# First attention of a fused decoder: own tracks for projections, outputs and gates, scores in two row groups, resident biases, an eight-deep weight ring

## The edit

- The projections of the first attention, its output with the first norm, and the gates become three tracks of their own; `q_m` and `kT` get a second buffer.
- Scores are made for a pair of sequences: the mask matmuls come first, then four matmuls that contract over 64 partitions (heads 0 to 7 or 8 to 15) with 256 columns, each half of the heads into a bank of its own. The softmax step `att_shift` takes one bank; `k_x` holds half as many columns.
- The output biases of both sparse stages stay in SBUF (`b_out`), and VectorE adds them block by block, by an expert number that it loads to a register.
- Stage 6's weight ring is eight blocks deep and shares its memory (`early`) with `k_x`, `v_x` and `probsT`.
- The merged order is written anew for all engines.

```diff
-RING = {"stage": {3: 2, 6: 3}, "stage_b": {3: 2, 6: 4}}
+RING = {3: 2, 6: 8}
...
+def projections(g):
+    return [(kind, g) for kind in ("att_in", "set_up", "att_k", "att_q", "att_v") if g == 0 or kind != "set_up"] + [
+        ("w_split", g, k) for k in range(PIECES) if g == 0]
...
 def dense(g):
-    out = norm(g, 0) + [("gates", g), ("up", g, 0)]
+    out = [("up", g, 0)]
...
-            [x for p in parts for x in staging(p, 6)])
+            [x for p in parts for x in staging(p, 6)], [x for g in range(GROUPS) for x in projections(g)],
+            [x for g in range(GROUPS) for x in [("att_out", g)] + norm(g, 0)],
+            [(kind, g) for g in range(GROUPS) for kind in ("ctx_tok", "ctx_in", "gates")])
...
+        n_k, n_v, n_p, n_w = 4 * (PAIRS // 2) * S, SEQS * TILES * QUAD, SLOTS * TILES * P, RING[6] * STAGED[6]
+        early = sb("early", [P, max(n_w, n_k + n_v + n_p)])
+        staged = {3: sb("staged3", [P, RING[3], wide[3], STAGED[3]]),
+                  6: early[:, 0:n_w].rearrange("p (r o c) -> p r o c", o=1, c=STAGED[6])}
+        b_out = {st: sb(f"b_out{st}", [P, E * D]) for st in (3, 6)}
...
-        q_m = sb("q_m", [P, SEQS, 2, S])
-        kT = sb("kT", [P, SEQS, S])
-        k_x = sb("k_x", [P, 2, 2, PAIRS, S])
+        q_m = sb("q_m", [P, 2, SEQS, 2, S])
+        kT = sb("kT", [P, 2, SEQS, S])
+        k_x = early[:, 0:n_k].rearrange("p (r b a k) -> p r b a k", r=2, b=2, k=S)
...
-                    past = units_before[p, st] + k - RING[kind][st]
+                    past = units_before[p, st] + k - RING[st]
                     if past >= 0:
                         n = order.hid[ups[st][past]]
                         sp.wait_ge(hid_done[n % 2], n // 2 + 1)
+                    elif st == 6:
+                        m = order.mix["down", GROUPS - 1, E - 1]
+                        sp.wait_ge(mix_full[m % 2], m // 2 + 1)
...
+            for st in (3, 6):
+                act.dma_start(b_out[st][:].rearrange("p (e c) -> p e c", e=E),
+                              t[f"b_out{st}"].rearrange("e p c -> p e c")).then_inc(b_out_in, 16)
...
+                    if js[0] % 4 == 0:
+                        dve.load(regs[st], expert_of[p, st][0:1, js[0]:js[0] + 4])
...
-                    ins = dve.tensor_tensor(rows_y[st][:, n % 2, at:at + len(js)],
-                                            mix[:, m % 2, 0:len(js) * D].rearrange("p (j d) -> p j d", d=D),
-                                            staged_b[st][:, k, 0:len(js)], ALU.add)
+                    for i, j in enumerate(js):
+                        e = dve.snap(regs[st][j % 4], min_val=0, max_val=E - 1)
+                        ins = dve.tensor_tensor(rows_y[st][:, n % 2, j % 4], mix[:, m % 2, i * D:(i + 1) * D],
+                                                b_out[st][:, bass.ds(e * D, D)], ALU.add)
...
                 elif kind == "att_scores":
-                    bank = take(u)
+                    halves = [take(u), take(u + 1)]
+                    for bank in halves:
+                        pe.matmul(bank, identb, causal, start=True, stop=False)
...
-                    pe.matmul(bank, q_m[:, b].rearrange("p a q -> p (a q)"),
-                              k_x[:, b // 2 % 2, b % 2].rearrange("p a k -> p (a k)"), start=True,
-                              stop=False).then_inc(scores_read, 1)
-                    pe.matmul(bank, identb, causal, start=False, stop=True).then_inc(light_full[bank_of[u]], 1)
+                    pe.wait_ge(k_x_done, order.count("D", ("att_keys", g, b)))
+                    for j in range(2):
+                        for h, bank in enumerate(halves):
+                            heads = slice(S * h, S * h + S)
+                            ins = pe.matmul(bank[:, j * G // 2:(j + 1) * G // 2],
+                                            q_m[heads, g % 2, 2 * b + j].rearrange("p a q -> p (a q)"),
+                                            k_x[heads, b % 2, j].rearrange("p a k -> p (a k)"), start=False, stop=(j == 1))
+                            if j == 1:
+                                ins.then_inc(light_full[bank_of[u + h]], 1)
```

More of the change, by code:

```diff
@@ L45 @@
 STAGED = {st: CHUNKS[st] * P + CHUNKS[st] for st in (3, 6)}
-RING = {"stage": {3: 2, 6: 3}, "stage_b": {3: 2, 6: 4}}
-ATT_PACK = [("ident", P, P), ("parity", P, 2), ("pair_mask", P, PAIRS), ("vmask", P, D), ("outmask", P, 2),
+RING = {3: 2, 6: 8}
+ATT_PACK = [("ident", P, P), ("parity", P, 2), ("pair_mask", P, PAIRS // 2), ("vmask", P, D), ("outmask", P, 2),
             ("mean_w", P, P), ("iota", P, E), ("eps", P, 1), ("w_attn", P, 3 * D),
@@ L76, in attention @@
 def attention():
-    out = [("att_in", 0), ("set_up", 0), ("att_k", 0), ("att_q", 0), ("ctx_tok", 0), ("ctx_in", 0), ("att_v", 0), ("att_keys", 0, 0),
-           ("att_keys", 0, 1)]
-    n_all = GROUPS * SEQS
+    out, n_all = [("att_keys", 0, 0), ("att_keys", 0, 1)], GROUPS * SEQS
     for n in range(n_all + 3):
@@ L83, in attention @@
         if n < n_all:
-            if b == 0 and g:
-                out.append(("att_q", g))
-            out.append(("att_scores", g, b))
+            if b % 2 == 0:
+                out.append(("att_scores", g, b // 2))
+            out.append(("att_shift", g, b))
         if n % 2 == 0 and 2 <= n < n_all - 2:
-            if b == SEQS - 2:
-                out.append(("att_k", g + 1))
             out.append(("att_keys", (n + 2) // SEQS, (n + 2) % SEQS // 2))
@@ L122, in staging @@
 def staging(p, st):
-    return [(kind, p, st, j) for js in units(p, st) for kind in RING for j in js]
+    return [("stage", p, st, j) for j in range(BLOCKS[p])]
 def blocks(p, st):
@@ L194, in work @@
     return WORK[step[0]] + ("G" if step[0] == "ln_turn" and step[2] == 3 else "")
-SIGNS = "ABCDEFGHIJKLMNOPQRSTUVWXYZabcdefghijklmnopqrstuvwxyz0123456789"
+SIGNS = "ABCDEFGHIJKLMNOPQRSTUVWXYZabcdefghijklmnopqrstuvwxyz0123456789!#$%&()*+,-./:;<=>?@"
 MERGED = (
[L200 to L221, removed]
@@ new lines @@
+    "334634343C4C5ACBC4AA6(BBA4C%46*C3B6BC4A46(ABBA6B)3C4CAB3BCA4CAABBBACCBBACACABBBACCBBACAC(ABBBACCBBACC8(B3!B!",
+    "39%564*3!34(A9)AB4CACB8BC9A!ACFGABFBCBAGCFCBBACAF(BBBAG(HAFCFCBBCAGAHFCFHBBAGABCFCBFBHGACFCFHBG8BF!!F9HGF!93",
+    "H53846F9!AHABMFLCG3MBACFLCFBCGKHA4ALBABBACFGCFCBBACAFHBBB3GF4FHGAACFCBFBCGACAFHBBBAHACFGCKCFBBC8MBA%BF!*!G39",
+    "(!)3F59H4AAHB8CF9!BACABFCGAC3HB3BMFB4F46(LAGMACLFCBKFCBLGCAA(BAHBBHAFCGFCBCBAACKFMBBBAHGAFCCB%BFC*GC8(BA!)3B",
+    "!395F4!3H9AHAB4FCGAC8BFCB9CAA!B3BH6FB(4AGA(FCCB%FBC*CAA(BFBH)BAHGMAFLCGFCBCFBGCAAMBABHBACFLCFBCBGACK8LHBB3!!",
@@ new lines @@
+    "K953F46!AM9ABHKFMGFFCNxG8xFxCBx9CxAxFBx!xCGAAHB3BHBF4(FGNFH(FHFHGM3F4FLGMFHLNAGKCFLCBKCAFBCGAMABFBBHAHACFTTG",
+    "CFCBBACAPHB%BF*(QB)TAGACPFQCCBxPBxFCQxxGT8HBP!P!QPAx9RFQxBx!xPT9HTP(Q8PF9xQ!xGFxRx(TPTHPQPRFxQxxPxHTPTQMPFxQ",
+    "RxLxG3xMTLT5PPQPRFxQxGxFTPHPQPRFQGTFPHPQFRGTPARATBACFCBXKBHFLGCKFCMBFGAHABABACFcBFHBGWFFWGFHVWFHV3H%64*MUL(M",
+    "U)YWLW34bVKLKCMWKMVV34CAxxNxUCxxV(xUxVAxBUbBBA(aVbUCaCABWBACVNZCUVAbBBbABaACC%BB*CAC8NbBB!aU!Zda(9Z!a9Za8Z9!",
+    "aXFXWG3TTWZVF5GPWAQbVTPPAQFQxCcBxxa)ACxUTBCPVPQCUBxPRBxZQAxWFxBTaTGZHPVbPQPAxQRxPBxWTPQWTxPAxQxRxAxFWTTFVbGF",
@@ new lines @@
+    "WaCVPbQUCFaxWxWUxBZxYBCaAVZGWAbVVHBUBHV(PBPUQAXRVPBPCTQTPUaxRQxAVTbxUBPWPVCPQUR8VTQU!PWPQFWVRFGWTPHVRF!TUF9H",
+    "VG!UcFW9FHVGeW8Fg9F!HFXGHFMGFbLFGbFaHFbGHFahMFHLFWGZZWFdVbFGWHVFHGUhbFaWWFGHFVbFWaHKV2H22aJ2LZh22a2Z2KaZMaZM",
+    "LbMaLZcaKZLcbUnKYVnbUVMUVaUbKVMaUZXaZWxNxbVjxxkUxjVnajbxkxbUxk2j2jbjkjlWa2jkjb2NkWajnllVZkWZbjdV2bjjalnkbUjl",
+    "V2jaUljWakZk2TZTaj2cjlaVZkWnjaZkPbjQ2aPTlnZQPjaxjQxkTZlxbxP2jQbjkxjxla2jkbxPxla2PRjQZTaPTkZQnPbxjxjxkRxePa2g",
+    "jQTTPkPQ2PQxbhPxlRnPxQTjRPjlQTjkjl2jkPl2PQjRPkhjnRTjTkjl2jknjl2jkjl2jkjl2kjnjkXjl2jknjl2jkjl2jkjl2kjjkjl2hjn",
@@ new lines @@
+    "kjl2jkWj2jkjl2klWjjVkWjlV2jnjlckUUk2WjYW2jVllWnnVnVUVUrjVkUnjVbUkj2jkbj2jalWkjbVj2lajlUXVZrkUbk2bZjdnajWkj2W",
+    "jkjV2bklljnqa2jjaljklZqk2anqZjcaZpkqjqa2jpjlWnjlkrsZkj2bjal2jkjlVZ2aUkZpnbjVjkbj2jalnkbjlUk2qja2jljqkjqZk2aj",
+    "nlWpjjkslZnk2jbjp2VjklWja2ljbkqje2lkgpjnjksjj2klhnjl2jkjl2jkjl2kjjkjlnj2kjl2jkhjl2jkjl2kjjkjl2jnkjl2jklj2lnn",
+    "nrjkjnjkkj2jl2jkjl2jkrjl2kjnjqkj2jkljqn2jkljlp2jkjl2kjnjkjl2qjknj2jlkqjlp2qjjklrsk2pjnjkjl2jknjl2jkjl2jkjlkj",
+    "jkjlqnjkjjlkqjlpqjjklskpjqjkjlpnjjlkskjljlnrrqqpqqqppsqps",
@@ L233, in merged_work @@
     return out
-LIGHT_USES = {"att_in": 1, "att_k": 1, "att_q": 1, "att_v": 2, "ctx_in": 1, "ctx_l": 1, "ctx_kv": 2, "att_scores": 1,
+LIGHT_USES = {"att_in": 1, "att_k": 1, "att_q": 1, "att_v": 2, "ctx_in": 1, "ctx_l": 1, "ctx_kv": 2, "att_scores": 2,
               "att_turn": 1, "att_values": 1, "att_out": 1, "ln_turn": 1, "router": 1, "route": 1, "rows_turn": 1,
@@ L249, in given_back @@
 def given_back(e, step):
+    if step[0] == "att_shift":
+        return (("att_scores", step[1], step[2] // 2), 1) if e == "D" else (None, 0)
     if step[0] in ("att_heads", "ln_split"):
[L252 to L255, removed]
```

(117 more changed lines are left out.)

10 lines of the change are left out of this document (removed), and 3 rows, old and new, of the table WORK.

## The computation

```python
x = layernorm(x + attn(x, W_attn, b_attn, W_proj, b_proj))   # causal, 16 heads of 8
x = layernorm(x + dense(x))    # all 8 experts (128 -> 256 -> 128, relu), weighted by a gate from ctx and tokens
x = layernorm(x + moe(x))      # top 2 of 8 experts, 128 -> 128 -> 128, with biases
x = layernorm(x + cummean(x))  # uniform causal attention: the mean of the tokens so far
x = layernorm(x + xattn(x, ctx))  # one head, bias on q, k, v
x = layernorm(x + moe(x))      # top 2 of 8 experts, 128 -> 512 -> 128, softmax of the two, with biases
```

## The kernel as it stood

| | |
|---|---|
| Time, median of 3 | 866.86 us (864.83 to 870.96) |
| Profiled execution | 867.52 us, span 865.7 us, mean granted TensorE clock 0.943 |
| TensorE (PE) busy | 731.2 us, 84% |
| VectorE (DVE) busy | 538.5 us, 62% |
| ScalarE (ACT) busy | 475.7 us, 55% |
| GpSimd (POOL) busy | 387.7 us, 45% |
| DMA | 98.45 MB, mean 114 GB/s |
| Chain that ended last | PE 36%, POOL 19%, issue 15%, DVE 11%, DMA 9% |

### Its profile

The page is one execution under the profiler, slowest core; times in us unless marked ns, Lnnn a source line. Parts: engine busy times, 40 slices in busy tenths (PEclk is TensorE's granted clock), DMA queues, the critical chain, the costliest instruction groups (busy, mean ns, idle before and its releaser), DMA issues.

```text
span 865.7 us, 18385 instructions
## 1 busy us (share of the span) xinstructions
PE 731.2 (84%) x5898; PEld 608.5 (70%) x5936; DVE 538.5 (62%) x2028; ACT 475.7 (55%) x1215; POOL 387.7 (45%) x425
## 2 busy tenths in 40 slices
PE   5869989989999999987789979799987898858830
PEld 2446867868688688974578868688977788858730
DVE  3767687777788867576888788664521566504304
ACT  2535446454553755464478745668754687636611
POOL 4706007033065840427793165744076643554233
PEclk9989999999999999999999989879999899989975
DMA  9900000000003203046335412558788766767721
GB/s 298 270 2 14 1 14 1 14 2 13 1 2 89 64 20 87 1 138 175 93 88 150 125 50 83 177 138 251 197 250 255 191 184 171 217 187 217 197 72 52
DMA packets 135662, 98.45 MB, mean 114 GB/s; under 512 B 24080, under 2 KB 119312, under 8 KB 135312
## 3 DMA queue, kind: packets, MB, share of 16 engines
q1 hardware_dynamic: 126656, 77.58, 32.4%
q0 software_dynamic: 8192, 16.79, 6.3%
q10 hardware_dynamic: 720, 2.90, 0.9%
HBM read 70.03 MB, written 27.20 MB: 112 GB/s over the span
## 4 chain that ended last, share of the span: by engine, by line
PE 36%; POOL 19%; issue 15%; DVE 11%; DMA 9%; ACT 4%; SPq 4%; another core or an unknown queue 1%; POOLq 0%; ACTq 0%; DVEq 0%
PE mix L1242 9%; POOL rows_back L696 9%; POOL rows_sorted L681 8%; PE light L1175 4%; PE hid L1266 3%; DMA rows_back<-rows_done,slot 3%; PE hid L1224 2%; PE hid L1225 2%; PE hid L1226 2%; PE mix L1287 2%; PE light L1195 2%; DMA staged<-in_w_in 2%; ACT x_all L797 2%; PE light L1183 2%; PE light L1204 1%
## 5 line engine op out<-in xcount | busy, mean ns | idle before, releaser
L681 POOL DMA_INDIRECT rows_sorted<-x_all,slot x128 | 127.5, 996 | 100.6 <-DVE slot L1051 63.2
L696 POOL DMA_INDIRECT rows_back<-rows_done,slot x128 | 122.1, 954 | 101.9 <-issue 48.8
L828 ACT ACTIVATE hidden_s<-hid,staged 128x128 f32<-128x128 f32 x425 | 120.5, 367 | 80.9 <-PE hid L1266 80.5
L1266 PE MATMUL hid<-rowsT,staged 128*128 128x128 f32 x850 | 121.4, 289 | 21.6 <-DMA staged<-in_w_in 15.1
L1266 PEld LDWEIGHTS hid<-rowsT,staged 128*128 128x128 f32 x850 | 108.9, 201 | 31.7 <-issue 19.4
L1242 PEld LDWEIGHTS mix<-late 128*128 128x128 f32 x1024 | 122.5, 192 | 7.7 <-issue 3.8
L1242 PE MATMUL mix<-late 128*128 128x128 f32 x1024 | 124.7, 276 | 0.2
L1002 DVE TENSOR_TENSOR rows_y<-mix,staged_b 128x128 f32<-128x128 f32 (+2 forms) x107 | 39.3, 369 | 116.7 <-PE mix L1287 115.4
L814 ACT ACTIVATE late<-hid 128x512 f32<-128x512 f32 x128 | 73.5, 595 | 61.7 <-PE hid L1226 58.0
L1287 PE MATMUL mix<-late,hidden_s 128*128 x680 | 92.1, 279 | 4.8 <-ACT hidden_s L828 4.0
L666 POOL TENSOR_SCALAR picked<-gate_src 128x256 f32<-128x256 f32 x64 | 56.9, 889 | 85.1 <-DVE gate L908 82.4
(11 more groups left out here) (144 smaller groups left out, 1281.1 us busy)
## 6 DMA issues: line engine op xcount, KB each, us to landing
staged<-in_w_in SPq DMA_DIRECT2D x85, 258.0 KB
staged_b<-in_b_out SPq DMA_DIRECT2D x170, 64.0 KB
rows<-rows_sorted SPq DMA_DIRECT2D x38, 256.0 KB
rows_done<-rows_y SPq DMA_DIRECT2D x38, 256.0 KB, 3.3
staged<-in_w_in SPq DMA_DIRECT2D x85, 64.5 KB
rows_sorted<-rows SPq DMA_DIRECT2D x2, 1984.0 KB, 13.0
x_all<-in_x SPq DMA_DIRECT2D x8, 256.0 KB, 6.9
rows_sorted<-x_all,slot POOLq DMA_INDIRECT x128
```

The source lines that it names most:

```text
L681: pool.indirect_dma_start(out=rows_sorted[p], out_offset=bass.IndirectOffsetOnAxis(slot[p, st][:, TILES * k + i, c:c + 1], 0), in_=x_all[: ...
L696: pool.indirect_dma_start(out=rows_back[n % 2][:, c, i], out_offset=None, in_=rows_done[p], in_offset=bass.IndirectOffsetOnAxis(slot[p, st ...
L828: ins = act.activation(hidden_s[st][:, k % 2, j * P:(j + 1) * P], hid[:, n % 2, j * P:(j + 1) * P], ACT.Relu, bias=staged[st][:, r, place[ ...
L1266: ins = pe.matmul(hid[:, n % 2, c * P:(c + 1) * P], weights, rowsT[st][:, c if st == 3 else unit % 4], start=True, stop=True)
```

## On the chip

Run time went down by 4.7%.

| | before | after |
|---|---|---|
| Time, median of 4 | 865.85 us (860.35 to 870.96) | 826.63 us (824.67 to 828.64) |
| Ratio, 95% interval | | 0.953 (0.9488 to 0.9573) |
| Span of the profiled execution | 865.7 us | 826.8 us |
| Mean granted TensorE clock | 0.943 | 0.930 |

The change makes the kernel 39 us faster. From the page after: the busy engines, some tenths of the 40 slices, and the shares of the chain that ended last.

What follows compares the result with a forecast made beforehand. TensorE was taken to set the pace in the first attention and dense feed-forward, and to be busiest, with waits, in the sparse part. 866.9 less 25 (scores) less 9 (ring and bias loads) gave 833 us, range 808 to 858.

Steps and rivals of the forecast that it cites:

- The row groups: Scores matmuls on TensorE: 72.4 us at a factor of 1.87 become 39 us, 33.5 us less.
- the first step: Scores' relief on TensorE: about three quarters of 33.5 us reaches the end, 25 us, since some 10% of the stage is waits.
- Buffers and tracks: First attention's projections: own tracks and double buffers spread them; given no gain.
- The ring of weight blocks: Sparse part: ring of eight removes most of TensorE's 10.2 us wait for staged weights; with 170 fewer bias loads, 9 us.
- VectorE's bias additions: Output biases, now added one per block on VectorE: hidden behind TensorE, charged nothing.
- The other side: Row groups run one after the other and the ring holds back first sparse blocks: about 880 us; slower by over 1%, 0.06.
- The halved key expansion on VectorE: Key expansion on VectorE halves from 40.1 us, off the path.

## Afterwards

### Why the sum was right and its terms were not

**The row groups.** The forecast took 33.5 us off TensorE, by dividing the scores' 72.4 us of busy time by the factor that 64-wide column groups show (65 ns against 122 ns a record, 1.87). The factor nearly held: with all score matmuls in one row group a pair of sequences takes 1.92 us, with two row groups 1.06, 1.8 times less. The Trainium skill, "TensorE: Matmul & The Clock Gate", section "Part 3: Packing small matmuls — row/col tiling", says that small matmuls can run concurrently in different tiles of the array. The table of its section "Why this matters for your kernels" says that a single matmul with 32 contraction rows takes as long as one with 128. The trace agrees with both, for 64 rows: the two row groups take 1.06 us for a pair where one alone takes 1.92, and the old form with all 128 rows took 0.86 to 0.96 us for each sequence, 1.7 to 1.9 for two.

The base of the division was too large. Busy time counts a matmul up to the modelled end of its record, when the next one has already started: scores that the trace lists with 1.12 us are followed after 0.96 us. From start to start 64 sequences at 0.86 to 0.96 us are 55 to 61 us, not 72.4, and 32 pairs at 1.06 us are 34. So the scores relieved TensorE of 21 to 27 us. Each pair's two mask matmuls now take 0.54 us instead of 0.44 as well, which the forecast did not have; with them the relief is 18 to 24 us.

**How much of it reaches the end** is where the first step failed too: "about three quarters should reach the end, 25 us". With the row groups alone undone the kernel took 844.0 us instead of 826.6, so they give 17.4 of the 28.3 us by which the scores' busy time differs between the two, three fifths. The loss lies at both ends of the attention. In the first 80 us a quarter of the scores (66 of 256 records) is made while TensorE is busy for only 57.7 us; the first dense down matmul starts 3.3 us earlier for the row groups (74.6 against 77.9 us). From 80 to 340 us TensorE is full with and without them (259.3 and 259.6 of 260 us), and there the relief counts: the first down matmul of the first sparse stage starts 18.5 us earlier (297.1 against 315.6 us). After that nothing more is gained: the dense part, up to its last down matmul, ends 18.4 us earlier (516.7 against 535.1 us), since from 340 to 560 us TensorE waits for other engines either way (idle for 28.5 and 26.7 of 220 us), and its granted clock is 0.88 there with the row groups and 0.93 without. In the old order about the same relief, half of the score columns left out, gave 10.7 of 28.7 us: TensorE was idle for 14.2 of the 260 us between 80 and 340 us there, against 10.2 in the kernel before.

**Buffers and tracks** were given nothing, and that is the step that was most wrong. In the new kernel with one buffer for queries and keys the time was 835.7 us, 9.1 us more; TensorE waited 8.5 us for the evictions of the projections (1.7 us with two), and was busy for 253.4 us between 80 and 340 us instead of 259.3. Waits, some 10% by the forecast and 4% in this stretch of the kernel before, were named as a reason to lower the gain, when removing them was a gain of its own.

**The ring of weight blocks** was given 9 us together with the bias loads, and the sparse part (from the last dense down matmul to the last one of the second sparse stage) did get 8.9 us shorter. A ring of three instead of eight costs 3.0 us, which can't be told from the noise; resident biases alone gave the kernel before 6.0 us, clear of it. By the traces the sparse part takes 283.5 us before, 277.6 with resident biases alone, 278.9 in the new kernel with a ring of three and 274.6 with eight, so how the 9 us divide is not sharp. With the bias loads off the queue TensorE's wait for weights after 560 us halves, from 10.2 to 5.4 us, at an unchanged ring of three, and the 4.9 us of it before 560 us, which the forecast did not count, are gone. That VectorE's bias additions, now one per block, are hidden held: the kernel before got faster with them.

**The other side** was 880 us, by row groups that run one after the other and a ring that holds back the first sparse blocks since it shares the attention's buffers. Neither came: even with all score matmuls in one row group the kernel took 844.0 us, and among TensorE's waits in the new kernel none is for weights.

**What stays open.** The halved key expansion on VectorE was held to be off the path, and no run tried it alone, nor the new order and tracks. With row groups, second buffers and deep ring all undone the kernel took 859.4 us, 7.1 below the kernel before (3 to 16 by the interval), and the biases account for 6.0 of that. But scores in one row group are 3 to 10 us more work for TensorE than the old scores were, so this difference makes the order look worth less than it is. By the share of 17.4 us for 27.5 us from start to start (32 pairs at 0.86 us), the 18 to 24 us of relief against the old scores would be worth some 11 to 15 us, an estimate; then 6 to 10 us would be left for order, tracks and key expansion together.

**The main cause**, then, is in the attention and dense part, which ends 30.2 us earlier of 39 in all: the scores in two row groups, which shorten TensorE's work (17.4 us with them alone undone), and the second buffers for queries and keys (9.1 us), which keep it full. The resident biases and the ring give 6.0 and 3.0 us; the four sum to 35.5 of 39.2 us, and the rest is in their joint effect (three undone at once cost 32.8 us, one by one 29.5), in the order and in the noise. That the forecast of 833 us came near the 826.6 was luck in the dense part: 8 us too much for the row groups, 9 too little for the buffers.

### What to carry to other kernels

A relief of the busiest engine is worth what the stretch can use: 28 us less busy time gave 11 us in an order with 4% of idle time in its best stretch, and 17 us in one without. Take the size of the relief from start to start, not from busy time, which counts overlapping ends twice (72.4 us here for 55 to 61 us of scores). Before lowering a forecast for such waits, ask whether the same change removes them (here a second buffer for the projections' results), and price that as a term of its own. When a stream of loads seems too shallow, look at what else is in its queue first: taking the small bias loads away halved the wait that a ring nearly three times as deep was meant for. Whether their bytes or their waits did the harm is not separated: after 560 us SyncE, which issues the loads in order, waited 11.1 us in all to refill a bias buffer that VectorE had not yet read, with later weight loads behind it, and these waits went with the bias loads.

### What the hardware showed beside this

A relieved TensorE can run slower. The mean granted clock fell from 0.943 to 0.930, and between 340 and 560 us from 0.96 to 0.88; what this cost in time, no run separates. Twice in that stretch the clock fell to half after TensorE had been idle for about half of the time or more: it was busy for 4.0 of the 10 us from 358 to 368, and the granted clock was then half (1.2 of 2.4 GHz) until 383 us; it was busy for 4.1 of the 8 us from 520 to 528, and the clock was half until some 551 us. A matmul group of which a part falls on such places, the 64x512 one of the cross-attention's keys, has a mean of 869 ns after and 703 ns before; two of its 16 records, at 375.5 and 376.5 us, took 1.1 and 1.2 us.

The two halves of the scores go to a PSUM bank each. The Trainium skill, "TensorEngine Tiling (Array Packing)", section "Gotcha 1: PSUM Pressure", says that different row tiles can't use one bank at the same time; no run here put both into one.
